# Outputs computed among the late products, and the first node block updated as tiles 0 to 2 and tiles 3 to 6

### What does this kernel compute?

```python
h = relu(layernorm(x))
# layer 0: weights of each edge from its attributes, gather, multiply, sum by target node
w = relu(edge_attr @ W1.T + b1) @ W2.T + b2
agg = segment_sum(w * h[src], dst)
x = x + relu(h @ Ws.T + bs + agg @ Wn.T + bn)
# layer 1: mean over the edges of a linear map of the gathered rows
h = relu(layernorm(x))
x = x + segment_sum(h[src] @ W + b, dst) / clip(degree, 1)
```

### Which lines change?

The first block is cut in two for the updates: tiles 3 to 6 are updated in the loop, at group 151, and only tiles 0 to 2 after it. The placing of repeated products in the loop goes down to sizes of 7 tiles from slot 180 on (14 elsewhere). An output block is computed among the late entries, two entries after the one that completes its sums, directly from the sums without ScalarE's copy, through one PSUM tile and the buffers `xb` and `rb`; only the block of tiles 0 to 6 comes after the last merge. The merge writes one strip of 256 columns by three matmuls, and VectorE adds it in one operation; the copy ahead of the selections goes. The load of x for the outputs (`x_fin`) moves from behind load 11 to ahead of load 6.

```diff
-FINAL = {6: 16, 5: 32, 4: 52, 3: 72, 2: 96, 1: 124}
+STARTS = [0, 3, *range(Q, TILES, Q)]
+SIZES = [end - first for first, end in zip(STARTS, [*STARTS[1:], TILES])]
+FINAL = {7: 16, 6: 32, 5: 52, 4: 72, 3: 96, 2: 124, 1: 150}
-    if clash or not now or max(sizes) < 2 * Q:
+    if clash or not now or max(sizes) < (2 * Q if AT < 180 else Q):
...
+FINISH = {6: 7, 5: 11, 4: 16, 3: 21, 2: 25, 1: 30}
+WHOLE = {k: max(r for r in range(1, len(LATE)) if k not in FINISH or LATE[r][0] < FINISH[k]) for k in OUT_ORDER}
+OUTPUT = {k: min(WHOLE[k] + 2, len(LATE)) for k in OUT_ORDER}
...
             store_block(UPDATES - 1, ORDER[-1])
+            sp.wait_ge(x1_out, 16 * UPDATES)
+            sp.wait_ge(counted, FILL0[GROUPS])
+            sp.dma_start(h_all[:, 0:TILES * D], x1_dram).then_inc(x_fin_in, 16)
             stage_done_with(1)
...
                 load_counts(r)
+                for n, k in enumerate(between):
+                    if r == OUTPUT[k] + RING + 1:
+                        store_output(n, k)
...
-            act.wait_ge(sums_ready, 1)
-            for it in range(BLOCKS):
-                last_sums(it, it % 2)
...
             def merge(event, u):
-                for m in range(CHUNKS):
-                    last = nc.tensor.matmul(merge_ps[:, SPAN[m]], folds[u][:, m, :], select[u][:, SPAN[m]], start=True, stop=True)
-                last.then_inc(merged, 1)
+                common = NEAR[1][0]
+                nc.tensor.matmul(merge_ps[:, common:CW], folds[u][:, 1, :], select[u][:, SPAN[1]], start=True, stop=False)
+                nc.tensor.matmul(merge_ps[:, common:P], folds[u][:, 0, :], select[u][:, common:P], start=False, stop=True)
+                nc.tensor.matmul(merge_ps[:, 0:common], folds[u][:, 0, :], select[u][:, 0:common], start=True, stop=True).then_inc(merged, 1)
...
             for r in range(len(LATE)):
                 late_apply(r, 0)
+                late_apply(r, 1)
                 if r > 0:
                     merge(len(EVENTS) + r - 1, 1 + (r - 1) % 2)
-                late_apply(r, 1)
+                for n, k in enumerate(OUT_ORDER):
+                    if r == OUTPUT[k]:
+                        pe.wait_ge(merge_added, len(EVENTS) + WHOLE[k] + 1)
+                        last_products(n, k)
...
             def select_nodes(event, t, u):
-                nc.vector.tensor_copy(node_now[:, :], column_node[:, t * CHUNKS:(t + 1) * CHUNKS]).then_inc(node_copied, 1)
-                dve.wait_ge(node_copied, event + 1)
...
             def merge_add(event, t):
                 base = dve.value_load(turn_base[0:1, t:t + 1], min_val=0, max_val=FRONT + NPAD)
-                for m in range(CHUNKS):
-                    to = acc[1][:, bass.ds(base + NEAR[m][0], NEAR[m][1] - NEAR[m][0])]
-                    nc.vector.tensor_tensor(to, to, merge_ps[:, SPAN[m]], ALU.add).then_inc(merge_added, 1)
+                to = acc[1][:, bass.ds(base, CW)]
+                nc.vector.tensor_tensor(to, to, merge_ps, ALU.add).then_inc(merge_added, 1)
...
+            def output(n, k):
+                o, done = (xb, rb)[n % 2], 4 * n
+                deg, inv = stat[:, 0, 0:Q], stat[:, 1, 0:Q]
+                dve.wait_ge(f_done, n + 1)
+                nc.vector.tensor_single_scalar(deg, w_ps[:, 0:Q, D], 1.0, ALU.max).then_inc(scaled, 1)
+                nc.vector.reciprocal(inv, deg).then_inc(scaled, 1)
+                nc.vector.tensor_tensor(o[:, :, :], w_ps[:, 0:Q, 0:D], inv.unsqueeze(2).to_broadcast([P, Q, D]), ALU.mult).then_inc(scaled, 1)
+                nc.vector.tensor_tensor(o[:, :, :], o[:, :, :], x_fin[:, k * Q:(k + 1) * Q, :], ALU.add).then_inc(out_ready, 1)
...
             for r in range(len(LATE)):
                 if r > 0:
                     fold(2 * event, u, banks[2 * r % len(banks)])
+                    fold(2 * event + 1, u, banks[(2 * r + 1) % len(banks)])
                     select_nodes(event, LATE[r][0], u)
                     dve.wait_ge(merged, event)
                     merge_add(event - 1, LATE[r - 1][0])
-                    fold(2 * event + 1, u, banks[(2 * r + 1) % len(banks)])
+                for n, k in enumerate(OUT_ORDER):
+                    if r == OUTPUT[k] + 1:
+                        output(n, k)
```

More of the change, by code:

```diff
@@ L111 @@
 CLOSE = [count_slot(end * U - 1) for end in END]
-FINAL = {6: 16, 5: 32, 4: 52, 3: 72, 2: 96, 1: 124}
+STARTS = [0, 3, *range(Q, TILES, Q)]
+SIZES = [end - first for first, end in zip(STARTS, [*STARTS[1:], TILES])]
+CUTS = [min(4, (size + 1) // 2) if size < Q else 4 for size in SIZES]
+UPDATES = len(STARTS)
+FINAL = {7: 16, 6: 32, 5: 52, 4: 72, 3: 96, 2: 124, 1: 150}
 MERGES = {close + 3 for close in CLOSE}
 UPDATE = {k: next(u for u in range(g, g + 9) if u not in MERGES and u + 1 not in MERGES) for k, g in FINAL.items()}
-ORDER = [6, 5, 4, 3, 2, 1, 0]
+ORDER = [7, 6, 5, 4, 3, 2, 1, 0]
+OUT_ORDER = [6, 5, 4, 3, 2, 1, 0]
 DVE_STEPS = 12
@@ L123, in ready_tiles @@
 def ready_tiles(t):
-    return Q * sum(ready <= CLOSE[t] + 1 for ready in READY.values())
+    return sum(SIZES[k] for k, ready in READY.items() if ready <= CLOSE[t] + 1)
 EARLY = [ready_tiles(t) for t in range(TURNS)]
@@ L144 @@
 TAKEN = {e.slot + m for e in EVENTS for m in range(CHUNKS)}
-OPEN = {1: READY[4], 0: READY[1]}
+OPEN = {1: READY[5], 0: READY[2]}
 OUTSIDE = [TILES - EARLY[t] for t in range(TURNS)]
@@ L150 @@
 USED = [-S, -S]
-AT = READY[4] + 1
+AT = READY[5] + 1
 while AT < GROUPS - 7:
@@ L154 @@
     now = [u for u in OPEN if AT > OPEN[u] and AT >= USED[u] + S]
-    lowest = Q * min(k for k in READY if READY[k] < AT)
+    lowest = STARTS[min(k for k in READY if READY[k] < AT)]
     closed = [t for t in range(TURNS - 1) if CLOSE[t] + S <= AT]
     sizes = [min(HALF_TILES, OUTSIDE[t] - lowest) for t in closed]
-    if clash or not now or max(sizes) < 2 * Q:
+    if clash or not now or max(sizes) < (2 * Q if AT < 180 else Q):
         AT += 1
@@ L200, in parts_wait @@
 def parts_wait(lo):
-    return DVE_STEPS * ((TILES - lo + Q - 1) // Q)
+    return DVE_STEPS * sum(first + size > lo for first, size in zip(STARTS, SIZES))
 def gnn_program(nc, x, src_ids, src_cols, dst_ids, dst_flat, edge_flat, w1b, w2t, b2, wst, bs, wnt, bn, w, b, out):
@@ L328, in gnn_program @@
                 *[stages[1][:, u * HALF_TILES:(u + 1) * HALF_TILES, :] for u in range(2)]]
-        at2 = [stage_words[0][0:D1, u * Q * P:(u + 1) * Q * P].rearrange("p (q n) -> p q n", n=P) for u in range(2)]
         hid_ps = ctx.enter_context(nc.psum_tensor("hid_ps", [P, 2 * HALF], F32))
@@ L356, in low_hot, with tiles_of @@
             return hot16[:, start + first:start + last]
-        def block(t, k):
-            return t[:, k * Q * D:(k + 1) * Q * D]
+        def tiles_of(t, first, size):
+            return t[:, first * D:(first + size) * D]
         def early_jobs(t):
@@ L467, in gnn_program @@
         out_ready = sem("out_ready")
-        out_written = sem("out_written")
+        out_written = [sem(f"out_written{u}") for u in range(2)]
         r_go = sem("r_go")
@@ L491, in nodes, with written, block_of @@
             return t.rearrange("(t p) d -> p t d", p=P)
+        def written(n):
+            return 16 * (n // 2 + 1 + (n % 2 == 0 or n >= BLOCKS))
+        def block_of(n):
+            return ORDER[n] if n < UPDATES else n - UPDATES
         def block_loads(n):
@@ L496, in block_loads @@
             for order in range(n + 1):
-                k = ORDER[order] if order < BLOCKS else order - BLOCKS
-                done += 48 if k == BLOCKS - 1 else 32
+                k = block_of(order)
+                done += 48 if k == UPDATES - 1 else 32
             return done
@@ L665, in _, with store_output @@
                 load_counts(r)
+            def store_output(n, k):
+                o, t0 = (xb, rb)[n % 2], k * Q
+                full = Q if k < BLOCKS - 1 else Q - 1
+                sp.wait_ge(out_ready, n + 1)
+                sp.dma_start(nodes(out[t0 * P:(t0 + full) * P, :]), o[:, 0:full, :]).then_inc(out_written[n % 2], 16)
+                if k == BLOCKS - 1:
+                    sp.dma_start(out[(TILES - 1) * P:N, :], o[0:LAST, Q - 1, :]).then_inc(out_written[n % 2], 16)
+            between = [k for k in OUT_ORDER if OUTPUT[k] + RING + 1 < len(LATE) - 1]
             for r in range(RING, len(LATE) - 1):
@@ L679, in _ @@
                 sp.wait_ge(x_fin_in, 16)
+                for n in (BLOCKS - 2, BLOCKS - 1):
+                    sp.wait_ge(out_written[n % 2], written(n))
                 sp.sem_inc(r_go, 1)
@@ L693, in _ @@
                         sp.dma_start(ea[0][half * HI:half * HI + ER, :], rows[:, half * HALF:(half + 1) * HALF]).then_inc(r_in, 16)
[L694 to L697, removed]
+                for k in range(UPDATES):
+                    load_block(UPDATES + k, k)
+                    store_block(UPDATES + k, k)
+                sp.wait_ge(dve_up, 2 * UPDATES * DVE_STEPS)
                 sp.dma_start(nodes(table[1]), parts1_rows[:, :, :]).then_inc(r_table, 16)
```

(113 more changed lines are left out.)

97 lines of the change are left out of this document (48 added, 49 removed).

### What does the profiler show before the change?

How to read it: one execution, slowest core, us unless ns; L and a number is a source line. 1 busy time by engine, 2 the same in 40 slices (tenths; PEclk the granted TensorE clock), 3 DMA queues, 4 the chain that set the end, 5 groups by cost and what they waited for, 6 DMA issues and landing times.

```text
span 2194.0 us, 44371 instructions
## 1 busy us (share of the span) xinstructions
PE 1894.7 (86%) x13923; PEld 1418.8 (65%) x13924; DVE 1653.8 (75%) x5083; ACT 931.7 (42%) x1604; POOL 1525.4 (70%) x1597
## 2 busy tenths in 40 slices
PE   0977889888889999999999988998988889867897
PEld 0764556655666666776767666776766677755676
DVE  8988777886787777776776778777767888874565
ACT  3214656665565555554554433433333333332001
POOL 5777777777777777777777777777777777776000
PEclk9968999999999999999999999999989998877897
DMA  6434545535345445444443443444443343342551
GB/s 161 138 78 127 202 147 174 175 114 170 108 131 176 113 129 177 126 124 133 121 118 108 112 125 91 123 136 116 123 133 103 92 128 89 78 115 53 197 169 45
DMA packets 177187, 278.56 MB, mean 127 GB/s; under 512 B 89223, under 2 KB 129463, under 8 KB 171114
## 3 DMA queue, kind: packets, MB, share of 16 engines
q1 hardware_dynamic: 122060, 140.18, 20.5%
q0 software_dynamic: 50016, 76.92, 15.9%
q10 hardware_dynamic: 4896, 58.72, 6.9%
HBM read 185.63 MB, written 90.04 MB: 126 GB/s over the span
## 4 chain that ended last, share of the span: by engine, by line
POOL 56%; issue 21%; PE 10%; DVE 7%; DMA 3%; ACT 1%; POOLq 1%; DVEq 1%; SPq 0%; ACTq 0%
POOL gat L748 56%; PE apply_ps L1024 2%; PE count_ps L1002 2%; DMA gat<-node_table,idx 2%; PE w_ps L989 1%; PE agg_ps L1011 1%; PE hid_ps L1024 1%; DVE h_all L1439 1%; DVE hot L1410 1%; DVE acc L1427 1%; PE hid_ps L980 1%; PE count_ps L1024 1%; DMA arena<-edge_flat 1%; PE count_ps L1173 1%; ACT stage_words L858 1%
## 5 line engine op out<-in xcount | busy, mean ns | idle before, releaser
L748 POOL DMA_INDIRECT gat<-node_table,idx x1563 | 1508.0, 965 | 483.9 <-issue 480.8
L858 ACT ACTIVATE stage_words<-count_ps 128x490 f32 (+6 forms) x1208 | 658.2, 545 | 882.0 <-PE count_ps L1002 774.8
L1439 DVE TENSOR_SCALAR h_all<-iota,num_now 128x490 f16<-128x490 f16 (+6 forms) x1568 | 620.9, 396 | 47.9 <-PE count_ps L1002 40.6
L989 PE MATMUL w_ps<-w2t_sb,arena 97*128 97x96 f32 x3136 | 470.4, 300 | 196.3 <-DVE arena L1510 194.8
L989 PEld LDWEIGHTS w_ps<-w2t_sb,arena 97*128 97x128 f32 x3136 | 447.2, 216 | 248.5 <-DVE arena L1510 226.6
L1002 PE MATMUL count_ps<-h_all 128*128 128x490 f16 (+6 forms) x2416 | 567.2, 342 | 20.9 <-ACT stage_words L858 13.5
L1441 DVE TENSOR_SCALAR h_all<-iota,num_now 128x256 f16<-128x256 f16 (+1 forms) x1568 | 447.9, 286 | 0.0
L1510 DVE TENSOR_TENSOR arena<-w_ps,gat 128x768 f32<-128x768 f32 x196 | 186.7, 952 | 233.9 <-DMA gat<-node_table,idx 233.6
L1002 PEld LDWEIGHTS count_ps<-h_all 128*128 128x128 f16 x2416 | 222.1, 107 | 212.2 <-issue 109.4
L1011 PEld LDWEIGHTS agg_ps<-hot,arena 128*96 128x96 f32 x3136 | 317.0, 176 | 28.1 <-issue 9.3
L1011 PE MATMUL agg_ps<-hot,arena 128*96 128x96 f32 x3136 | 322.0, 259 | 6.3 <-DVE acc L1452 6.3
(11 more groups left out here) (166 smaller groups left out, 948.9 us busy)
## 6 DMA issues: line engine op xcount, KB each, us to landing
acc<-counts_dram SPq DMA_DIRECT2D x21, 1344.0 KB
gat<-node_table,idx POOLq DMA_INDIRECT x1563
edge_parts<-arena SPq DMA_DIRECT2D x196, 108.0 KB
arena<-edge_parts SPq DMA_DIRECT2D x392, 54.0 KB
arena<-edge_flat SPq DMA_DIRECT2D x49, 288.0 KB
counts_dram<-stage_words ACTq DMA_DIRECT2D x5, 2688.0 KB
counts_dram<-stage_words ACTq DMA_DIRECT2D x4, 3136.0 KB
acc<-counts_dram SPq DMA_DIRECT2D x14, 896.0 KB, 4.7
```

What stands on the lines that cost most here:

```text
L748: pool.indirect_dma_start(gat[s][:, j, :], None, table[0], bass.IndirectOffsetOnAxis(ap=idx[s][:, j:j + 1], axis=0)).then_inc(gat_in[s], 16)
L858: nc.scalar.activation(stages[t % 2][:, :, bass.ds(at_column + part * x.nodes, x.nodes)], count_ps[fill % BANKS][:, 0:x.keys].rearrange("p ...
L989: last = nc.tensor.matmul(w_ps[:, j, 0:D], hid[:, j * P:(j + 1) * P], w2t_sb[:, :], start=True, stop=True)
L1439: nc.vector.tensor_scalar(key_hot(v, tile, x), iota16[:, 0:x.keys].rearrange("p (q r) -> p q r", q=Q), now[:, 0, j:j + 1], None, ALU.is_equal)
```

### What were the times without the change?

| | before |
|---|---|
| median of 3 runs | 2192.01 us |
| the profiled execution's own time | 2195.85 us |
| its span | 2194.0 us |
| PE, PEld, DVE busy | 1894.7, 1418.8, 1653.8 us |
| ACT, POOL busy | 931.7, 1525.4 us |
| mean granted TensorE clock | 0.92 |
| DMA | 278.56 MB, 127 GB/s |

### What happened to the run time?

The kernel now needs 1.3% less time.

The kernel after takes 2164.88 us, the median of 4 runs (2163.63 to 2168.42), against 2193.01 us before (2191.48 to 2194.95 in 4 runs): a ratio of 0.9874, with a 95% interval from 0.9857 to 0.9891. The span of the profiled execution is 2162.8 us, 31.2 us less than before.

A forecast was written before the change was run, and what follows sets the result against it. GpSimd's gathers were taken to set the pace to about 2020 us, so only the last 174 us counted. Terms +2 -22 -2 were taken as near -25 us with rounding, giving 2167 us, range 2155 to 2177.

The forecast's parts named there:

- The end was to give -22 us: After the late entries: seven output blocks took 31.8 us; one block stays, about 10 us, so -22 us.
- Six outputs were to cost 3.5 us each among the entries: Late stretch: each output takes 3.00 us of TensorE and about 2.2 of VectorE, overlapping only partly: +21 us.
- a wash: Late stretch: entries take about 90 us against 109, but six outputs add 21 us.
- +2 was forecast: Late stretch: the net term for cheaper entries and six added outputs, +2 us.
- its terms +2, -22 and -2: Late stretch +2, end -22, last update -2 us; taken as near -25 us with the parts' rounding.
- Entries of 3 tiles were to take 2.25 us and entries of 7 tiles 2.4 us: Late entries bound by VectorE: one addition of 0.29 us with its gap and a small copy go, from 2.88 us.
- forecast 4.1: Late entries of 14 tiles: bound by TensorE, 3.50 us of products and a merge, about 4.1 us.
- a forecast of 90: Late stretch: the 34 loaded entries, without outputs, take about 90 us against 109.
- The last update, of three tiles instead of seven, was to give -2 us: Last update after the loop: three tiles and no longer seven, -2 us.
- Work moved into the loop was to cost nothing: Loop, up to about 2020 us: GpSimd's gathers set the pace, so products moved there cost nothing.
- Stores and the early load of x might have kept the loads of the counts waiting: Slower way: ring loads queue behind x and output writes, starving TensorE some 15 us, near 2198 us; slower 0.03.

### Why was the prediction right?

The prediction was 2167 us, 25 us under the 2192.0 us of the kernel before, with a range of 2155 to 2177; the measured time is 2164.88 us, 28.1 us under the 2193.0 us measured beside it. In what follows, a late entry is the product of what the loop left of one turn's counts; the late stretch runs from TensorE's first late entry loaded from DRAM to the last addition to the sums, and the end from there to the end of the span.

The main cause of the outcome is that the late entries became cheaper. With all outputs behind the last merge the late stretch took 93.5 us, against 113.9 us before: 20.4 us less for 34 entries either way. One addition by VectorE stands where two stood, and 266 source tiles where 343 did, so that an entry of 7 tiles takes 2.41 us instead of 2.88, one of 3 tiles 2.22, and 6 entries of 14 tiles are left of 9. The rest of the 31.2 us between the two profiled executions is smaller. The end fell from 32.5 to 26.5 us with all seven outputs still in it: before, TensorE's first output product began 4.7 us behind the last addition, after a gap and ScalarE's copy, and without the copy it began 1.2 us ahead of that addition's end. No run takes out the copy alone, so that reading is of the traces. Placing six outputs among the entries is worth 4.4 us, the last update 5.1 us, and 4.7 us were lost because the loop ended later.

Taken away one at a time, by the ratios to the kernel before, the parts are worth: the small repeated products at the end of the loop about 11.6 us, the division of the first block 9.9 us, the place of the outputs 5.7 us; the merge in one strip, done alone in the kernel before, 6.8 us. These do not add up, since each depends on the others (sum 34 us), and each is uncertain by some 2 to 4 us: the interval of the kernel with the outputs last overlaps that of the kernel after.

- The end was to give -22 us: it fell from 32.5 to 9.5 us, -23.0 us. One block of products (3.32 us), VectorE's four operations and the store were left, as forecast. But that is not what the place of the outputs is worth. With them put back behind the last merge the end took 26.5 us and the late stretch 93.5 instead of 106.1 us, and the kernel 5.7 us more, not 22.
- Six outputs were to cost 3.5 us each among the entries, which made the late stretch a wash: this is the step that was mis-sized. An output cost 2.1 us there (12.6 us for six, not 21), and the stretch fell by 7.8 us where +2 was forecast. The 3.00 us of products were read from the end, where the granted clock was 0.50, the level of 1.2 GHz; among the entries it was 1.00, 2.4 GHz (but for 3.4 us from 2103.8 us on), and the same products took 1.62 us. The difference of the two, 1.38 us, is nearly all of the 1.4 us by which an output was priced too high. The clock column of the windows already showed 0.50 at the end before the change.
- The sum of the forecast does not give its total: its terms +2, -22 and -2 make -22 us, and the text took -25 for rounding. The three extra microseconds had no source. That the total came near is in part luck. The stretch beat its term by 9.8 us and the update its own by 3.1 us, and the loop, at which nothing was booked, took 4.7 us back.
- That the clock set the price of an output's products at the end is shown: with the outputs last and TensorE kept busy by matmuls whose results nothing reads, the clock stayed at 1.00 until all outputs were multiplied and the products took 1.63 us instead of 2.99. The kernel's ratio to the kernel before was 0.9876 instead of 0.9900, with intervals that overlap. The Trainium skill, TensorE: Matmul & The Clock Gate, section "Part 1: The HAM clock gate", says that the array's clock is throttled by default and that activity releases it. These two traces agree on the idle gaps (0.50 after them, 1.00 with them filled), but not on the release: once at 0.50, the clock stayed there through 15 us in which TensorE was recorded busy for 15.00.
- Entries of 3 tiles were to take 2.25 us and entries of 7 tiles 2.4 us: measured 2.22 and 2.41 us, and 4.17 us for 14 tiles (forecast 4.1). The late stretch without outputs, 93.5 us against a forecast of 90, bears out the sum.
- The last update, of three tiles instead of seven, was to give -2 us: the part came out 5.1 us shorter, but not by the size alone. Before, its granted clock was 0.71 and after 0.91. With seven tiles it took 20.4 us in an execution at 0.92, and 24.0 us in one at 0.75; with three tiles 19.4 us at 0.91 and 21.4 to 21.6 us in three others at 0.79 to 0.80. At like clocks the size is worth 1 to 3 us, the rest goes with the clock, which differs between executions.
- Work moved into the loop was to cost nothing: GpSimd's mean time for a gather hardly changed (965 and 968 ns) and no run showed a price. With the small products taken out of the loop again the kernel got slower by all that they save behind it, and its loop ended at 2029.8 us, no earlier than the kernel after's at 2027.8. Still, the loop of the profiled execution ended 4.7 us later than before, in all six experiments between 3.5 and 8.5 us later, and the kernel with the merge alone lost 7.0 of the 14.8 us in this way that it had gained behind the loop, by the traces. VectorE's 18 small test operations are not the cause: without them nothing changed. Only one execution of the kernel before was traced, and on another occasion than the experiments, so whether the change delays the loop, or the executions differ by themselves, stays open.
- Stores and the early load of x might have kept the loads of the counts waiting: in the late stretch TensorE waited for VectorE alone, 12.1 us in all, and for no load. The Trainium skill's page DMA: Bandwidth & Descriptors, section "Anatomy of one DMA", gives a fixed 2.0 us and the bytes at 436 GB/s for a transfer issued by GpSimd, by which an output block of 344 KB would be an estimated 2.8 us. The blocks here are issued by SyncE; they landed after 3.0 us in the kernel after and after 2.8 us in the one with the outputs last and TensorE kept busy (medians of three stores), which is near it.

### What carries over to other kernels?

When work is moved from a thin end of a kernel into a busy stretch, price it at the busy stretch's clock: read the granted clock of the window from which a duration is taken before using it in another. And book such a move as a difference of two sums, what the end loses and what the stretch gains: six outputs took 17.0 us off the end and put 12.6 us on the stretch. Where entries are bound by another engine's fixed work (here VectorE's 2.2 us each), fewer tiles pay only for entries whose products are longer than that, or that stand beside an output.

### What did the runs show of the hardware?

- In the kernel with the outputs last, the granted clock went from 1.00 to 0.50 in a stretch in which TensorE, 3.45 us busy of 5.00 and then 1.65 of 3.00, was waiting for VectorE. It then stayed at 0.50 through 15 us in which TensorE was recorded busy all the time, and in the kernel before it was 0.50 from 2162 us on. These products, small float32 matmuls of 97 columns, did not bring it back: 2.99 us for 14 against 1.62 us at 1.00.
- Matmuls of 128 columns whose results nothing reads, placed in TensorE's gaps, about 0.55 us for 7, held the clock at 1.00, and the late stretch was 1.0 us longer with them (94.5 against 93.5 us).
- A merge in three float32 matmuls with overlapping accumulation took hardly longer than one in two: entries of 14 tiles went from 4.10 to 4.17 us.
